# A gated recurrent unit with layer norm: variances from squares summed on ACT, gamma applied with the scaling, and another order of items

### What does this kernel compute?

```python
h = jnp.maximum(_layernorm(x), 0.0)
msg_e = h[src] @ W_msg.T + b_msg
messages = segment_sum(msg_e, dst, n_nodes)
msg = messages + jnp.mean(h, axis=0)
i_r, i_z, i_n = jnp.split(msg @ w_ih.T + b_ih, 3, axis=-1)
h_r, h_z, h_n = jnp.split(h @ w_hh.T + b_hh, 3, axis=-1)
r, z = sigmoid(i_r + h_r), sigmoid(i_z + h_z)
n = jnp.tanh(i_n + r * h_n)
h_next = (1.0 - z) * n + z * h
mu, var = mean(h_next, -1), mean((h_next - mean(h_next, -1)) ** 2, -1)
x = x + gamma * (h_next - mu) * rsqrt(var + 1e-5) + beta + messages
```

### What was edited?

The statistics on VectorE go. ACT squares the centred rows out of PSUM with a running sum for each row; GpSimd adds 128 times epsilon and takes the power -0.5; gamma is multiplied once with the root of 128, and one VectorE operation for each of four tiles multiplies the PSUM rows with the factor and gamma. For scattered items, and for odd plain items behind the first 39, VectorE adds the two blended terms, so the centring takes one matmul per tile and not two. The plain items behind the first 39 are spread evenly over the scattered ones. VectorE's steps stand in another order.

```diff
+            nc.vector.tensor_scalar(c.rows["gamma"][:, :], c.rows["gamma"][:, :], P ** 0.5, None, ALU.mult)
...
+    def joined(self, i):
+        kind, b = self.items[i]
+        return kind == "d" or i >= self.alone and b % 2 == 1
...
         def power(i):
-            self.ln.rows = self.rows(i)
-            self.ln.power(pool, self.c.minus_half, i)
+            n = self.rows(i)
+            pool.wait_ge(s["squared"], i + 1)
+            if i >= 4:
+                pool.wait_ge(s["zn"], i - 3)
+            nc.gpsimd.tensor_scalar(self.guarded[0:n, i % 4], self.square[0:n, i % 4], P * LN_EPS, None, ALU.add).then_inc(s["guarded"], 1)
+            pool.wait_ge(s["guarded"], i + 1)
+            nc.gpsimd.tensor_tensor(self.rstd[0:n, i % 4], self.guarded[0:n, i % 4], c.minus_half[0:n, :], ALU.pow).then_inc(s["rstd"], 1)
...
-        def statistics(i):
...
-        def parts(i):
...
-        def spreads(i):
...
-        def variance(i):
...
+        def sum_rows(i):
+            w = self.span(i)
+            dve.wait_ge(s["e"], i + 1)
+            if not self.joined(i):
+                dve.sem_inc(s["h"], 1)
+            else:
+                e = self.eT[:, i % self.ED, 0:w]
+                nc.vector.tensor_tensor(e, e, self.nT[:, i % self.ND, 0:w], ALU.add).then_inc(s["h"], 1)
...
-        def with_gamma(i):
+        def normalise(i):
             n = self.rows(i)
-            z = self.zn[0:n, i % self.GD]
-            dve.wait_ge(s["zn"], i + 1)
-            nc.vector.tensor_tensor(z, z, over_tiles(c.rows["gamma"][0:n, :], n), ALU.mult).then_inc(s["weighted"], 1)
+            dve.wait_ge(s["rstd"], i + 1)
+            for t in range(TPB):
+                last = nc.vector.scalar_tensor_tensor(self.zn[0:n, i % self.GD, t], self.p_y[i % 2][0:n, t * P:(t + 1) * P],
+                                                      self.rstd[0:n, i % 4, t:t + 1], c.rows["gamma"][0:n, :], ALU.mult, ALU.mult)
+            last.then_inc(s["zn"], 1)
...
-        return [(12, with_sums), (12, with_gamma), (12, with_beta), (6, step), (6, step_sums), (8, difference), (12, finish), (8, blend),
-                (9, statistics), (9, parts), (9, spreads), (9, variance)]
+        return [(10, normalise), (8, difference), (12, with_sums), (6, step), (8, blend), (12, with_beta), (6, step_sums), (8, sum_rows),
+                (12, finish)]
...
-        def scale(i):
+        def square(i):
             n = self.rows(i)
-            self.ln.rstd_ready.wait(act, i + 1)
+            act.wait_ge(s["back"], i + 1)
             if i >= self.GD:
                 act.wait_ge(s["y"], i - self.GD + 1)
             for t in range(TPB):
-                last = nc.scalar.activation(self.zn[0:n, i % self.GD, t], self.p_y[i % 2][0:n, t * P:(t + 1) * P], ACT.Copy,
-                                            scale=self.ln.m.rstd[0:n, i % 4, t:t + 1])
-            last.then_inc(s["zn"], 1)
+                last = nc.scalar.activation(self.zn[0:n, i % self.GD, t], self.p_y[i % 2][0:n, t * P:(t + 1) * P], ACT.Square,
+                                            accum_out=self.square[0:n, i % 4, t:t + 1])
+            last.then_inc(s["squared"], 1)
-        return [(6, reset), (6, keep), (3, lift_sums), (3, lift), (7, candidate), (10, scale)]
+        return [(6, reset), (6, keep), (3, lift_sums), (3, lift), (7, candidate), (9, square)]
...
         def back(i):
-            n = self.rows(i)
-            pe.wait_ge(s["e"], i + 1)
+            n, parts = self.rows(i), ((self.eT, self.ED), (self.nT, self.ND)) if not self.joined(i) else ((self.eT, self.ED),)
+            pe.wait_ge(s["h"], i + 1)
...
-                nc.tensor.matmul(to, self.eT[:, i % self.ED, part], c.center[:, :], start=True, stop=False)
-                last = nc.tensor.matmul(to, self.nT[:, i % self.ND, part], c.center[:, :], start=False, stop=True)
+                for k, (part, depth) in enumerate(parts):
+                    last = nc.tensor.matmul(self.p_y[i % 2][0:n, t * P:(t + 1) * P], part[:, i % depth, t * n:(t + 1) * n], c.center[:, :],
+                                            start=k == 0, stop=k == len(parts) - 1)
...
         items = [("n", b) for b in range(first)]
-        n = first
         for b in range(D):
             items.append(("d", b))
-            if n < N:
-                items.append(("n", n))
-                n += 1
-        items += [("n", b) for b in range(n, N)]
+            items += [("n", n) for n in range(first + (N - first) * b // D, first + (N - first) * (b + 1) // D)]
```

More of the change, by code:

```diff
@@ L1489, with __init__ @@
     HD, XD, TD, ND, ED, ZD, GD, YD, SD, WD = 4, 7, 7, 4, 3, 4, 4, 4, 5, 3
-    def __init__(self, w, c, items, nodes, dests, banks, before):
+    def __init__(self, w, c, items, nodes, dests, banks, before, alone):
         self.w, self.c, self.nc, self.items, self.count, self.before = w, c, w.nc, items, len(items), before
+        self.alone = alone
         self.tables = {"n": nodes, "d": dests}
@@ L1497, in __init__ @@
         self.rT, self.uT, self.vT, self.dT = (w.sb(f"g_{n}", [P, 2, BLK]) for n in ("rT", "uT", "vT", "dT"))
+        self.square, self.guarded, self.rstd = (w.sb(f"g_{n}", [P, 4, TPB]) for n in ("square", "guarded", "rstd"))
         self.zn, self.y = w.ring("g_zn", self.GD), w.ring("g_y", self.YD)
@@ L1500, in __init__ @@
         self.p_t, self.p_r, self.p_z, self.p_n, self.p_y, self.p_s, self.p_i = banks
-        self.ln = Moments(w, MomentTiles(w, "g_ln", 4), "g_ln", self.count)
         self.h_loaded, self.x_loaded, self.window_loaded, self.stored = (
             w.landing("g_h", self.HD), w.landing("g_x", self.XD), w.landing("g_window", self.WD), w.landing("g_stored", self.YD))
-        names = ("turned", "hT", "gate_r", "gate_n", "gate_z", "r", "z", "u", "v", "n", "d", "e", "back", "zn", "weighted", "biased", "y",
+        names = ("turned", "hT", "gate_r", "gate_n", "gate_z", "r", "z", "u", "v", "n", "d", "e", "h", "back", "squared", "guarded", "rstd", "zn", "biased", "y",
                  "summed", "tT", "tR", "with_sums")
@@ L1561, in gpsimd @@
     def gpsimd(self, pool):
+        nc, c, s = self.nc, self.c, self.s
         def power(i):
-            self.ln.rows = self.rows(i)
-            self.ln.power(pool, self.c.minus_half, i)
+            n = self.rows(i)
[5 more added lines that the diff above has]
+            nc.gpsimd.tensor_tensor(self.rstd[0:n, i % 4], self.guarded[0:n, i % 4], c.minus_half[0:n, :], ALU.pow).then_inc(s["rstd"], 1)
         return [(9, power)]
@@ L1603, in blend @@
                 s["e"], 1)
-        def statistics(i):
-            dve.wait_ge(s["back"], i + 1)
-            self.ln.rows = self.rows(i)
-            self.ln.statistics(tiles(self.p_y[i % 2][0:self.rows(i), :]), i)
-        def parts(i):
-            self.ln.rows = self.rows(i)
-            self.ln.parts(dve, i, centered=True)
-        def spreads(i):
-            self.ln.rows = self.rows(i)
-            self.ln.spreads(dve, i)
-        def variance(i):
-            self.ln.rows = self.rows(i)
-            self.ln.variance(dve, i)
+        def sum_rows(i):
[6 more added lines that the diff above has]
+                nc.vector.tensor_tensor(e, e, self.nT[:, i % self.ND, 0:w], ALU.add).then_inc(s["h"], 1)
         def with_sums(i):
@@ L1646, in finish @@
             n = self.rows(i)
-            dve.wait_ge(s["weighted"], i + 1)
+            dve.wait_ge(s["zn"], i + 1)
             dve.wait_ge(s["biased"], i + 1)
@@ L1762, in back @@
             for t in range(TPB):
-                to, part = self.p_y[i % 2][0:n, t * P:(t + 1) * P], slice(t * n, (t + 1) * n)
-                nc.tensor.matmul(to, self.eT[:, i % self.ED, part], c.center[:, :], start=True, stop=False)
-                last = nc.tensor.matmul(to, self.nT[:, i % self.ND, part], c.center[:, :], start=False, stop=True)
+                for k, (part, depth) in enumerate(parts):
+                    last = nc.tensor.matmul(self.p_y[i % 2][0:n, t * P:(t + 1) * P], part[:, i % depth, t * n:(t + 1) * n], c.center[:, :],
+                                            start=k == 0, stop=k == len(parts) - 1)
             last.then_inc(s["back"], 1)
@@ L2314, in second_phase @@
         items = [("n", b) for b in range(first)]
-        n = first
         for b in range(D):
             items.append(("d", b))
-            if n < N:
-                items.append(("n", n))
-                n += 1
-        items += [("n", b) for b in range(n, N)]
+            items += [("n", n) for n in range(first + (N - first) * b // D, first + (N - first) * (b + 1) // D)]
         st["g"] = Gru(w, c, items, (dram.n_h2, dram.n_x1, dram.n_x2), (dram.d_h2, dram.d_x1, dram.d_x2),
-                      (p_t, p_r, p_z, p_n, (p_y0, p_y1), p_s, p_i), st["s1"])
+                      (p_t, p_r, p_z, p_n, (p_y0, p_y1), p_s, p_i), st["s1"], first)
         edge = [("gate", 1, 0, 0), ("s1", len(places("s1", st["s1"])), 1, None), ("totals3", 1, 1, first)]
```

### What does the profiler show before the change?

How to read it: one execution, slowest core, us unless ns; L and a number is a source line. 1 busy time by engine, 2 the same in 40 slices (tenths; PEclk the granted TensorE clock), 3 DMA queues, 4 the chain that set the end, 5 groups by cost and what they waited for, 6 DMA issues and landing times. The chain is left out here.

```text
span 2906.1 us, 52054 instructions
## 1 busy us (share of the span) xinstructions
PE 2331.7 (80%) x14940; PEld 1877.0 (65%) x14940; DVE 2191.1 (75%) x8469; ACT 1749.0 (60%) x4428; POOL 1242.2 (43%) x1193
## 2 busy tenths in 40 slices
PE   4678845779678958899999999559999998877663
PEld 0156634767577846666777666358899997766552
DVE  7979946768445628998888899768888877887541
ACT  0269944668335546766555566346666668899741
POOL 5767777710570048822111122266544100065076
PEclk9989977989899969999999999779999999999897
DMA  2467645988788965554444444424444438954672
GB/s 76 121 206 222 217 116 151 291 253 232 205 249 228 292 180 153 167 168 153 131 145 134 127 148 149 136 83 126 123 134 137 119 95 233 272 161 147 159 209 69
DMA packets 626104, 488.23 MB, mean 168 GB/s; under 512 B 51242, under 2 KB 514597, under 8 KB 625812
## 3 DMA queue, kind: packets, MB, share of 16 engines
q1 hardware_dynamic: 593044, 453.29, 52.8%
q0 software_dynamic: 32768, 31.53, 4.8%
HBM read 291.59 MB, written 213.95 MB: 174 GB/s over the span
## 5 line engine op out<-in xcount | busy, mean ns | idle before, releaser
L234 POOL TENSOR_TENSOR b_g_ln_rstd<-b_g_ln_var,minus_half 128x4 f32<-128x4 f32 x126 | 154.8, 1228 | 490.6 <-DVE b_g_ln_var L218 490.6
L246 ACT ACTIVATE c_n_hn<-c_n_x,c_n_ln_shift,c_n_ln_rstd 128x128 f32<-128x128 f32 x784 | 326.2, 510 | 0.2 <-issue 0.2
L442 POOL DMA_INDIRECT c_arena<-d_x,at_src x100 | 99.5, 995 | 306.0 <-DMA c_arena<-s_x 280.7
L1705 ACT ACTIVATE b_g_zn<-b_p_y,b_g_ln_rstd 128x128 f32<-128x128 f32 x504 | 144.1, 372 | 102.1 <-POOL b_g_ln_rstd L234 102.1
L1764 PE MATMUL b_p_y<-b_center,b_g_eT 128*128 128x128 f32 x1008 | 198.9, 279 | 5.9 <-DVE b_g_eT L1602 5.9
L442 POOL DMA_INDIRECT b_e_x<-d_x,at_src x100 | 111.8, 1118 | 198.9 <-DMA b_e_x<-s_x 171.4
L1765 PE MATMUL b_p_y<-b_center,b_g_nT 128*128 128x128 f32 x1008 | 195.7, 276 | 0.0
L2092 PE MATMUL c_n_t<-ident,c_n_hn 128*128 128x128 f32 x784 | 120.8, 277 | 91.8 <-ACT c_n_hn L246 48.3
L442 POOL DMA_INDIRECT a_e_x<-d_h,at_src x100 | 99.7, 997 | 187.0 <-DMA a_e_x<-s_h 158.7
L1986 PE MATMUL c_p_f<-c_w_w_film,c_arena 128*128 128x256 f32 x800 | 176.8, 379 | 0.0
L1764 PEld LDWEIGHTS b_p_y<-b_center,b_g_eT 128*128 128x128 f32 x1008 | 152.7, 190 | 32.0 <-DVE b_g_eT L1602 28.4
(11 more groups left out here) (283 smaller groups left out, 7532.7 us busy)
## 6 DMA issues: line engine op xcount, KB each, us to landing
n_x<-a_n_y SPq DMA_DIRECT2D x98, 256.0 KB
n_h<-a_n_h SPq DMA_DIRECT2D x98, 256.0 KB, 3.7
b_g_h<-n_h SPq DMA_DIRECT2D x98, 256.0 KB, 3.1
b_g_x<-n_x SPq DMA_DIRECT2D x98, 256.0 KB, 3.6
n_x<-b_g_y SPq DMA_DIRECT2D x98, 256.0 KB, 2.0
c_n_x<-n_x SPq DMA_DIRECT2D x98, 256.0 KB, 3.5
a_n_x<-in_x SPq DMA_DIRECT2D x97, 256.0 KB, 4.0
out<-c_n_y SPq DMA_DIRECT2D x97, 256.0 KB, 3.4
```

The costliest lines, as they stand in the source:

```text
L234: self.nc.gpsimd.tensor_tensor(self.part(self.m.rstd, b)[:, 0], self.part(self.m.var, b)[:, 0], minus_half[0:self.rows, :], ALU.pow).then_ ...
L246: last = self.nc.scalar.activation(out[:, t], x[:, t], ACT.Relu, bias=self.column(self.m.shift, b, t), scale=self.column(self.m.rstd, b, t))
L442: nc.gpsimd.indirect_dma_start(out=self.x(b)[:, t], out_offset=None, in_=table, in_offset=bass.IndirectOffsetOnAxis(ap=column(b * TPB + t) ...
L1705: last = nc.scalar.activation(self.zn[0:n, i % self.GD, t], self.p_y[i % 2][0:n, t * P:(t + 1) * P], ACT.Copy, scale=self.ln.m.rstd[0:n, i ...
```

### What were the times without the change?

| | before |
|---|---|
| time, median of 3 | 2,908.6 us (2,905.1 to 2,913.75) |
| profiled execution, time and span | 2,907.81 us, 2,906.1 us |
| TensorE busy | 2,331.7 us (80%) |
| VectorE busy | 2,191.1 us (75%) |
| ACT busy | 1,749.0 us (60%) |
| GpSimd busy | 1,242.2 us (43%) |

### Faster or slower?

Slower: a run takes 0.58% more time than it did.

The changed kernel takes 2,923.0 us (median of 5 runs, 2,921.2 to 2,931.7) against 2,908.6 us: the ratio is 1.0058, 95% interval 1.0045 to 1.0070. It is slower by about 14 us where about 29 us less were forecast. The profiled execution has a span of 2,921.2 us.

What follows compares the result with a forecast made beforehand. GpSimd, TensorE and VectorE were taken to limit the gated unit in turn. The later part saves 25 to 40 us, the first stretch about cancels, and the net passes to the end: 2,880 us, range 2,845 to 2,920.

Steps and rivals of the forecast that it cites:

- the path of the row factor: Gated unit's factor chain over GpSimd: up to 14 us beside messages; not fitting, 0.6 us per item, 2,955 us; slower 0.17.
- the new order of items: Gated unit's later items: scattered ones spread over plain ones let 492 us run near one even limit, at 455 to 465 us.
- Work taken from TensorE: Gated unit's centring matmuls: second pass gone from 58 items, 0.85 us each by estimate, about 49 us of TensorE work.
- Work taken from VectorE: All 126 items of the gated unit: VectorE gains roughly 1.2 us each, half given back where the add is made.
- The part behind the first scattered store: Gated unit from first scattered store to last store: 492 us falls to 455 to 465 us, 25 to 40 us less.
- The first part, beside the messages: Gated unit's first stretch: some 17 items pay up to 0.8 us each, 14 us; later plain items gain about as much back.

### Why was the prediction wrong?

The forecast was 2,880 us (2,845 to 2,920), 29 us faster. The kernel took 2,923.0 us, 14 us slower. Two steps failed: the path of the row factor over GpSimd was priced at 14 us at most, and that only beside the messages; and the new order of items was counted as a gain.

What the runs showed in their place are two waits, and they are the main cause: VectorE waits in its own list for the factor from GpSimd (131.7 us in 112 waits), and the new order makes two users of one PSUM bank meet in a position, so TensorE waits for VectorE (31.4 us in 19 waits). The loss lies behind the first scattered store, where the unit went from 492.7 to 511.8 us. With the old order put back alone that part took 473.5 us and the kernel 2,891.5 us; with the scaling put last in VectorE's list alone, all work kept, 487.1 us and 2,896.6 us. Either makes the changed kernel faster than the one before (2,908.6 us), so it took both to make the change a loss.

- **Work taken from TensorE: about right for one item.** The forecast counted 0.85 us for each of 58 centring passes. In the trace the eight matmuls of an item whose two terms VectorE has added take 1.05 us and the sixteen of another 1.95 us, 0.9 us less. TensorE's busy time over the unit fell by 35 us, though, and not by the 49 us counted; why isn't settled.

- **Work taken from VectorE: counted too high.** 1.2 us for each of 126 items, half of it given back in 58, makes about 116 us. VectorE's busy time fell by 75 us. This didn't decide the outcome, since VectorE is no longer near its limit (about 80% busy behind 1,200 us).

- **The part behind the first scattered store: the size was there, without the waits.** The forecast put it at 455 to 465 us, from 492.7 us. With the factor made by one VectorE operation without the power, and the sums one position earlier, it took 467.4 us. That kernel leaves out GpSimd work that the change needs, so it isn't shown that the change itself can reach this.

- **The path of the row factor: named as the way to be slower and held for unlikely.** The forecast named the chain of matmul, squares, two GpSimd operations and scaling as the strongest way to be slower, with a chance of 0.17 for slower in all, and put no price on it in its sum. The chain did not fit. With the factor made on VectorE and no power the kernel took 2,876.0 us, 47 us less than the changed kernel; the unit was 26.7 us shorter behind the first scattered store and 23.3 us shorter ahead of it.

- **What was missed in that step is when GpSimd's operation can run.** Its addition of 4 numbers per row took 0.23 us while VectorE stood, and up to 2.49 us elsewhere; at 1,574.53 us it lasted until 0.09 us behind a run of VectorE operations with two SBUF inputs each. Before, GpSimd's power lay off VectorE's path, since ACT waited for the factor. Now VectorE waits for it itself, so the power's 1.04 us comes only when VectorE has run dry: 1.24 us of standing at 1,577.83 us. Without the addition the power was blocked in its place and VectorE still stood 0.90 us. With the scaling last in the list the addition took 0.228 us at the median, VectorE's wait for the factor vanished, and the kernel took 2,896.6 us. The Trainium skill, page "SBUF — State Buffer", section "Who interferes with whom", says that a VectorE instruction with two SBUF inputs contends with a GpSimd instruction that reads SBUF, because its second input comes through the shared read interface. The trace agrees: 2.15 us beside such operations, 0.23 us without them.

- **The first part, beside the messages: right in sum.** The forecast let 14 us be paid and given back there. The part went from 257.3 to 255.7 us. Without epsilon, so with one GpSimd operation and not two, it took 248.5 us: the second operation costs about 7 us there. With nothing of the factor on GpSimd it took 232.4 us; these 23 us can't all be laid to the change, since the kernel before made its power on GpSimd too.

- **The new order: counted as a gain, was a loss.** The forecast said that scattered items spread evenly would let TensorE and VectorE run near one limit. With the old order put back the changed kernel took 2,891.5 us, 32 us less, and the part behind the first scattered store was 38.3 us shorter, more than any edit to the factor gave there. Scattered items three places apart make the sums of one and the turning back of another fall in the same position (lags 2 and 11, 9 apart), and TensorE stands until VectorE has read the one bank, then VectorE stands for the late factor of that item (2.77 us in the timeline). Moving the sums one position earlier cut these waits of TensorE from 19 to 6 and shortened the unit by 22.4 us. The old order shortens it by 35.5 us; the 13 us between the two are not settled. Six meetings are left in the moved version (13.9 us of waits), and what the rest is was not tried.

The two losses overlap. With the old order put back VectorE's waits for the factor fell from 131.7 to 91.1 us, and with the scaling put last TensorE's 19 waits for the bank fell from 31.4 to 17.9 us. Of the unit's lengths, 50.0 us (factor, no power) and 22.4 us (meetings) came back one by one and 66.6 us together. The old order together with a cheaper path for the factor was not run, so which of the two waits weighs more in the whole kernel stays open.

### What carries over to other kernels?

When an engine's operation moves from one that had slack to one that is near its limit, look at who now waits in whose list, not only at the work saved: a helper that runs beside a busy engine can be blocked by that very engine, as GpSimd was here (0.23 us became 2.15 us). Before a GpSimd operation is put between two VectorE steps, look in the timeline whether its length varies with what VectorE does; if it does, put the dependent step later in VectorE's list, so that an operation that reads PSUM runs when the GpSimd operation is ready (the addition's median went from 0.44 to 0.23 us). When the order of items in a software pipeline changes, write down the distances between the lags of the users of each single buffer and compare them with the new spacing: here 9 was a multiple of 3 and not of 2.

### What did the runs show of the hardware?

- GpSimd can be held off over several VectorE operations that follow each other without a gap: an addition took 2.15 us over four of them, and a power 2.83 us in the kernel without epsilon, ending 0.87 us behind the last. It isn't always so. In the kernel before, the power beside two such operations ended only 0.26 us behind the second (1,569.45 + 1.39 = 1,570.84 against 1,570.58), which is too soon for a power that got in behind it and took 0.87 us more; why it got in earlier there is not settled:

```profile
1569.45 1.39 POOL L234 TENSOR_TENSOR b_g_ln_rstd<-b_g_ln_var,minus_half 128x4 f32<-128x4 f32 x1 [6.63 <-DVE b_g_ln_var L218]
...
1569.29 0.68 DVE L1634 TENSOR_TENSOR b_g_zn<-b_g_zn,b_r_gamma 128x512 f32<-128x512 f32 x1
1569.89 0.69 DVE L1643 TENSOR_TENSOR b_g_x<-b_g_x,b_r_beta 128x512 f32<-128x512 f32 x1
```

- The running sum on ACT cost no time here. Each square of 128x128 shows an extra record of about 0.2 us that reads the accumulator, but the four squares with their records took from 1,568.62 to 1,569.76 us, 1.14 us; four plain scalings took 1.14 us before.
- A wait of TensorE can cost more than its length. Behind the wait of 1.81 us that ended at 1,580.30 the centring of a scattered item (L1771) took 1.92 us, and 1.04 us where TensorE had not waited (the kernel with earlier sums). Of the 19 waits four were followed by such a slow centring (1.91 or 1.92 us); behind the other 15 it took 1.04 us. The granted clock of the stretch 1,580 to 1,590 us was 0.83, so partly at 1.2 and not 2.4 GHz, against 1.00 in the ten us before.
